# Half copies of strip k+2 at the end of turn k, and transposes for the direct half

**Profile.** The page is one execution under the profiler, slowest core; times in us unless marked ns, Lnnn a source line. Parts: engine busy times, 40 slices in busy tenths (PEclk is TensorE's granted clock), DMA queues, the critical chain, the costliest instruction groups (busy, mean ns, idle before and its releaser), DMA issues.

```text
span 10014.1 us, 436345 instructions
## 1 busy us (share of the span) xinstructions
PE 8753.9 (87%) x161186; PEld 5804.4 (58%) x161186; DVE 8281.7 (83%) x25336; ACT 5476.4 (55%) x13698; POOL 394.9 (4%) x1701
## 2 busy tenths in 40 slices
PE   2989889898898988989899898988989889898898
PEld 1474665746557475564755647466474665746557
DVE  6898888978888888888888878888897888978877
ACT  2474654736547365563745637455474654736547
POOL 2000000000000000000000000000000000000000
PEclk9999999999999999999999999999999999999999
DMA  5344443444434444344444434434344443444433
GB/s 152 104 129 122 106 124 103 129 121 106 125 103 130 118 110 123 105 126 115 116 121 106 125 105 126 123 106 124 104 128 121 107 124 103 129 120 107 124 87 78
DMA packets 743210, 1160.26 MB, mean 116 GB/s; under 512 B 108488, under 2 KB 250616, under 8 KB 742728
## 3 DMA queue, kind: packets, MB, share of 16 engines
q1 hardware_dynamic: 742856, 1155.14, 43.9%
HBM read 877.88 MB, written 276.82 MB: 115 GB/s over the span
## 4 chain that ended last, share of the span: by engine, by line
PE 46%; DVE 28%; issue 13%; ACT 7%; DVEq 2%; DMA 2%; SPq 1%; ACTq 0%; POOL 0%; POOLq 0%
PE tps L432 27%; PE tps L433 9%; DVE yp L781 6%; ACT xparts L620 6%; DVE xparts L969 5%; DVE bst L759 5%; DVE acc L959 3%; DVE acc L958 3%; PE pj L418 3%; PE tps L508 2%; DVE xparts L971 2%; DVE halo L786 2%; PE tps L515 1%; DVE halo L785 1%; PE pf L486 1%
## 5 line engine op out<-in xcount | busy, mean ns | idle before, releaser
L432 PE MATMUL tps<-xs,wc 128*128 128x512 f32 x6144 | 2846.7, 599 | 27.0 <-POOL halo L353 27.0
L508 PE MATMUL tps<-wring,xparts 32*128 32x64 f32 x32768 | 1888.9, 294 | 930.0 <-DVE xparts L971 930.0
L508 PEld LDWEIGHTS tps<-wring,xparts 32*128 32x128 f32 x32768 | 1530.4, 187 | 1318.9 <-DVE xparts L971 965.8
L432 PEld LDWEIGHTS tps<-xs,wc 128*128 128x128 f32 x6144 | 1142.7, 189 | 1601.4 <-issue 1601.3
L591 ACT ACTIVATE yp<-tps 128x256 f32<-128x256 f32 x1024 | 648.7, 634 | 2419.4 <-PE tps L433 2419.4
L661 ACT ACTIVATE tcols<-tps 128x1024 f32<-128x1024 f32 x1024 | 1049.5, 1025 | 1437.1 <-PE tps L515 1437.1
L515 PE MATMUL tps<-wring,xparts 32*128 32x64 f16 x98304 | 1682.1, 190 | 0.0
L515 PEld LDWEIGHTS tps<-wring,xparts 32*128 32x128 f16 x98304 | 1638.3, 103 | 0.1
L969 DVE TENSOR_TENSOR xparts<-acc,xparts 128x512 f16<-128x512 f32 x1024 | 709.1, 692 | 537.0 <-ACT xparts L620 537.0
L433 PE MATMUL tps<-halo,wh 96*128 96x512 f32 x2048 | 1048.2, 592 | 0.0
L857 DVE SCALAR_TENSOR_TENSOR x<-tps,sm,yp 128x256 f32 x1024 | 495.3, 484 | 588.6 <-ACT yp L591 449.8
(11 more groups left out here) (200 smaller groups left out, 12756.7 us busy)
## 6 DMA issues: line engine op xcount, KB each, us to landing
xs<-in_x SPq DMA_DIRECT2D x2048, 256.0 KB, 3.8
out<-halo SPq DMA_DIRECT2D x1024, 256.0 KB
halo<-in_x SPq DMA_DIRECT2D x3072, 64.0 KB, 2.6
wring<-wj_scratch SPq DMA_DIRECT2D x1024, 128.0 KB, 4.3
wj_scratch<-wring SPq DMA_DIRECT2D x64, 128.0 KB, 2.3
x<-in_d_all SPq DMA_DIRECT2D x1, 1152.0 KB
x<-in_e_main SPq DMA_DIRECT2D x1, 576.0 KB
tr<-in_trig SPq DMA_DIRECT2D x1, 256.0 KB
```

The lines of the kernel that those rows point to most:

```text
L432: nc.tensor.matmul(cps[u], wc[:, t], xs[:, u // 2, u % 2, t:t + W], start=t == 0, stop=False)
L508: nc.tensor.matmul(tps[:, o:o + 4 * C], xn[rows, v, sg, p], wplain[rows, u], start=True, stop=False)
```

**Starting point.**

| | before |
|---|---|
| median of 3 runs | 10012.8 us (10010.52 to 10024.23) |
| the profiled execution | 10015.87 us, span 10014.1 us |
| PE busy | 8753.9 us (87%) |
| PEld busy | 5804.4 us (58%) |
| DVE busy | 8281.7 us (83%) |
| ACT busy | 5476.4 us (55%) |
| POOL busy | 394.9 us (4%) |
| DMA | 1160.26 MB, mean 116 GB/s |

**Task.**

```python
def _L0_conv_ref(x, w_experts, bias, fc_w, fc_b):      # 16 images, 16 channels, 512 x 512
    routing = softmax(x.mean(axis=(2, 3)) @ fc_w.T + fc_b, axis=1)
    kernels = einsum('bn,noihw->boihw', routing, w_experts)
    return conv3x3(reflect_pad(x), kernels) + bias

def _L1_conv_ref(x, w_real, w_imag, b_real, b_imag):
    X = rfftn(x, axes=(-2, -1))                        # complex 3x3 convolution over the spectrum
    Yr = _rconv(Xr, wr) - _rconv(Xi, wi) + b_real
    Yi = _rconv(Xr, wi) + _rconv(Xi, wr) + b_imag
    return irfftn(complex(Yr, Yi), axes=(-2, -1))

x = x + _L0_conv_ref(_gn(x), ...)                      # _gn: normalisation over groups of 2 channels
x = x + _L1_conv_ref(_gn(x), ...)
```

**Modification.** Three things change. In ScalarE's mix turn k the two half copies, which were those of strip k+1 right after the copy to `tcols`, become those of strip k+2 and stand at the end of the turn; those of strip 1 stand ahead of the first turn. In VectorE's mix turn the unfold of strip k-2 comes ahead of the subtraction for strip k+1, and not behind it. The four TensorE multiplications by the identity in `rows_back` become transposes.

```diff
@@ rows_back (TensorE)
                     for m in range(4):
-                        nc.tensor.matmul(yb[:, m * P:(m + 1) * P], tcols[:, v, 2 * m], idm[:], start=m == 0, stop=False)
+                        nc.tensor.matmul(yb[:, m * P:(m + 1) * P], tcols[:, v, 2 * m], idm[:], start=m == 0, stop=False,
+                                         is_transpose=True)
@@ ScalarE, ahead of the mix turns
                 nc.scalar.activation(f16[:], ffull, ACT.Copy).then_inc(s["g1_fl"], 1)
+                products_high(b * NS + 1, 1)
@@ mix_turn (ScalarE)
                                              ACT.Copy).then_inc(s["t_copied"], 1)
-                        if not (last and u == UN - 1):
-                            products_high(k + 1, 1 - v)
                         if not (last and u >= UN - 2):
                             normalise(k + 2, i + 2, v)
                         if not (isinstance(it, int) and it == 0 and u == 0):
                             keep_output(k - 1, i - 1, 1 - v)
+                        if not (last and u >= UN - 2):
+                            products_high(k + 2, v)
@@ mix_turn (VectorE)
+                        if not (first and u < 2):
+                            unfold(k - 2, i - 2, v, (b * (NS // 2) + it * 2 + (u - 2) // 2 + 1) * 16)
                         if not (last and u == UN - 1):
                             products_low(k + 1, 1 - v)
-                        if not (first and u < 2):
-                            unfold(k - 2, i - 2, v, (b * (NS // 2) + it * 2 + (u - 2) // 2 + 1) * 16)
```

**Effect.** Run time went down by 5.1%.

| | before | after |
|---|---|---|
| median of four runs | 10014.42 us (10010.52 to 10024.23) | 9498.03 us (9496.95 to 9507.96) |
| ratio, 95% interval | | 0.9485 [0.9469, 0.9502] |
| span of the profiled execution | 10014.1 us | 9496.4 us |

The account below looks back on a forecast made before the run. VectorE was to become the limit at 4.53 us a turn. Last image 66 us, the 945 other turns 471 us idle plus 85 us overlap: 620 us at best, less a tenth, 550 us, giving 9460 us, range 9380 to 9620.

Parts of the forecast that it names:

- ScalarE's copies leave the loop: Mix stage: half copies made one turn earlier take ScalarE's copies out of the three-engine loop that sets the 5.04 us turn.
- The subtraction finds copies made an unfold earlier: Mix stage, VectorE: the subtraction waits for copies made about an unfold before it; the old wait costs 0.51 us a turn.
- VectorE becomes the limit, TensorE does not: Mix stage: engines' own turns left are VectorE 4.53 us, TensorE 4.19 us, ScalarE 3.73 us, so VectorE limits.
- The transposes are worth nothing: TensorE's transposes shorten at most TensorE, which no longer sets the turn; put at nothing.
- The way to be slower: Half copies of k+2 wait for VectorE's sine product, delaying column copy k+1; 0.1 us more a turn, 10115 us; slower 0.04.
- the gain in the 945 turns of all images but the last: Mix turns outside the last image: 471 us of idle time plus 0.09 us each of returning overlap, 85 us.
- a tenth: Taken off the 620 us sum for new short waits between ScalarE's stream and VectorE's products, and each image's first turns.
- The last image's term: Last image, loading no next image: about 1.05 us a turn, 66 us in 63 turns; turn from 5.24 to some 4.2 us.
- VectorE's turn of 4.53 us: Mix stage: VectorE's own turn after the change, 5.04 us less the 0.51 us wait.

**Why the prediction was right, and which term was too large.**

The forecast was 9460 us, and 9498.03 us was measured, a gain of 516 us (ratio 0.9485) where 550 us were expected.

The main cause is the order in which ScalarE makes the half copies, together with the unfold that VectorE now puts ahead of the subtraction. Before, one turn was a closed loop: TensorE's columns, ScalarE's copy of them, ScalarE's half copies, VectorE's subtraction, and then the next columns. In the trace of before the half copy starts at 704.69, the subtraction at 705.41, the columns at 706.76, their copy at 708.82 and the next half copy at 709.74: steps of 0.72, 1.35, 2.06 and 0.92 us. Together they are the whole turn, 5.05 us, up to this row of the next half copy:

```profile
709.74 0.62 ACT L620 ACTIVATE xparts<-acc 128x512 f16<-128x512 f32 x1
```

With the two new orders alone, and TensorE's work as it was, the kernel took 9500.77 us, the whole gain. VectorE's wait for the half copies went from 537.0 us to 2.5 us.

Point by point:

- *ScalarE's copies leave the loop.* Right. With ScalarE's order alone the kernel took 9718.29 us, 298 us below before.
- *The subtraction finds copies made an unfold earlier.* Right, and the unfold is needed for it: without VectorE's new order 211.7 us of waiting stay at the subtraction, and the time is 217.5 us longer than with both. VectorE's order alone gains nothing (10041.39 us, ratio 1.0025): inside a closed loop a step that fills a gap only moves the gap, which was again 0.42 us.
- *VectorE becomes the limit, TensorE does not.* Right. Two more VectorE instructions a turn, 0.34 us each from start to start, raised the changed kernel by 0.66 us a turn. TensorE waits 0.95 us for VectorE in a middle turn.
- *The transposes are worth nothing.* Right beside the new orders: 9498.03 us with them, 9500.77 us without, intervals that overlap almost wholly. It was not a property of the transposes, though. Put alone into the kernel before they cost 63 us (ratio 1.0066): TensorE stood idle for longer between two strips, its granted clock fell to 0.50 in some turns, and in the old loop the time of TensorE's columns counts. With two more multiplications a turn beside them, which nothing reads, the time was 10004.08 us.
- *Rival reading: TensorE's busy time fell by 500 us and the time by 516.* It is refuted: under the two new orders alone TensorE's busy time stayed at 8753.3 us, and the whole gain came.
- *The way to be slower: the half copies hold back ScalarE's copy of the columns, and ScalarE and VectorE alternate.* The first half came: in a middle turn the columns were done at 681.27, and their copy began at 681.74, behind the second half copy. It cost nothing there, since TensorE's next columns waited for VectorE all the same, until 683.91, and each turn became shorter, not longer by 0.1 us.

The term that was mis-sized is the gain in the 945 turns of all images but the last. The forecast gave each 0.50 us of idle time, the average over all waits, and 0.09 us of overlap that the wait had cost besides (products that wait for nothing start 0.33 us apart and last 0.42 us), 0.59 us in all. Steady turns fell from 5.10 to 4.60 us, 0.49 us. A steady stretch of before held 9.3 us in 23 waits, 0.40 us each, and with the 0.09 us of overlap that is the 0.49 us. The average of 0.50 us came from a total over all waits, and the first turns of an image hold longer ones, such as these two of before:

```profile
5388.52 0.69 DVE L969 TENSOR_TENSOR xparts<-acc,xparts 128x512 f16<-128x512 f32 x1 [3.23 <-ACT xparts L620]
5393.66 0.69 DVE L969 TENSOR_TENSOR xparts<-acc,xparts 128x512 f16<-128x512 f32 x1 [1.91 <-ACT xparts L620]
```

These waits left the subtraction too, but others came in the first turns. In the changed kernel VectorE waits 56.1 us, in 48 waits, for a strip that ScalarE normalises (line 615) ahead of the cosine product, where before it waited for none, and 17.6 us ahead of the unfold, where it was 2.9 us:

```profile
DVE acc L960 <- ACT xparts L615: 56.1, 48, 3.5
```

So the 945 turns gave about 466 us, where 556 us had been counted. The forecast had taken a tenth, 70 us, off its sum for just this, new short waits between ScalarE and VectorE and the first turns of each image; the new waits come to 71 us. The reason held, but a tenth was a guess, and that it fits so well is in part luck. The last image's term, 66 us, measured 60 us. VectorE's turn of 4.53 us was foretold from one turn of 5.04 us; the steady turns of after are 4.53 to 4.71 us long.

**What to carry to other kernels.**

When several engines each have idle time, look for the loop that they form, and cut it by making one step a turn earlier; then check that the consumer stands behind some other work of its own, or the wait comes back. A fall in an engine's busy time that matches the fall in time proves nothing: here the whole gain came without it, and TensorE waited for VectorE before and after. When a total of idle time is turned into a saving, read a turn's saving from a steady stretch, not from the sum over the whole run, which holds the first turns too.

**What the runs showed of the hardware.**

- Less TensorE work made the kernel slower. With the transposes alone the idle time before the columns was 1.36 us in the turn shown below, against 0.86 us before; the granted clock over the mix stages fell to 0.97, 0.95 and, in the last image, 0.89, where before it was 0.99 to 1.00, and a turn that it touched took 5.29 us against 5.05 us. In the changed kernel it was 0.99 to 1.00 over three mix stages, with steady turns of 4.60 us. From the run with the transposes alone, TensorE around one of the falls:

```profile
731.94 0.45 PE L508 MATMUL tps<-wring,xparts 32*128 32x64 f32 x8 [1.36 <-DVE xparts L972]
...
733.49 0.72 PE L515 MATMUL tps<-wring,xparts 32*128 32x64 f16 x24
...
735.05 1.91 PE L532 MATMUL pbf<-hm,tcols 128*128 128x128 f32 x8
```

  At the lower clock the Hilbert products (line 532) took 1.91 us against 1.06 us.

  The Trainium skill, "TensorE: Matmul & The Clock Gate", Part 4 (PE-mode transpose), says that the full clock does not engage for transposes. No run here has transposes by themselves; among other multiplications, four in every turn, the trace of the changed kernel shows 0.99 to 1.00. Whether the transposes or the idle time count for the fall in the run with the transposes alone is not told apart here. The run with added VectorE work, with the same transposes and longer turns, fell to 0.87.

- A mean granted clock of 0.87 cost nothing in that run, where TensorE had time to spare: in the stretch from 480 to 800 us VectorE waited 0.2 us in all for other engines.

- The changed kernel meets the lower clock too. In the first turns of the middle image TensorE stood still for 2.02 us (the row gives no engine that it waited for), the clock fell to 0.50 from 5161 to 5167 us, and two turns took 5.89 and 6.18 us. How much of this is the stop and how much the clock was not told apart:

```profile
5158.66 0.34 PE L508 MATMUL tps<-wring,xparts 32*128 32x64 f32 x5 [2.02 <-issue]
...
5161.00:5167.00 6.00, 6.00 (x140) 0.50 0.43 113
```

- Four f32 transposes of 128x128 are four instructions and take 0.49 us to the start of the next product (681.20 to 681.69 in the timeline of after); the four multiplications by the identity are eight and took 0.99 us (703.64 to 704.63 in the trace of before).
